# Routing three token blocks of four to their experts in grouped pieces, in an attention and mixture-of-experts layer

## The diff under test

Blocks 0 to 2 (1536 tokens, 3072 pairs of token and expert) are grouped by expert. For every pair a slot is worked out; GpSimd's indirect DMAs write the normed token rows to those slots in DRAM. The slots of an expert are cut into pieces of 512, and 13 pieces are enough for every possible routing. A plan, made on VectorE, gives for every piece its expert, its biases and the DRAM addresses. The split weights are written to DRAM (1 MB for an expert) and each pass fetches its own 1 MB into one of four buffers. A piece's rows are fetched, transposed by TensorE, split by VectorE and passed through the two layers; ScalarE copies the result with its bias, TensorE transposes it back, VectorE copies it and a DMA stores it. When all are stored, 24 indirect DMAs fetch the rows of every token, and VectorE adds them with their probabilities. Block 3 stays dense (8 passes), behind the 13 pieces; its norm and routing are spread beside the pieces. The layout of the SBUF region changes, and at the start the 6.5 MB of slots are filled with zeros by a DMA.

The core of the diff:

```diff
+SORTED_Q = T - QB
+N_SORTED = (TOPK * SORTED_Q + E * (QB - 1)) // QB
+N_PASS = N_SORTED + E
...
+for _k in range(PLAN_PARTS):
+    at_step(FIRST_STEP[-2] + 3 + _k, "plan", _k)
+at_step(FIRST_STEP[-1] + 6, "rows_turn", 0)
+at_step(N_STEPS + 11, "x_split", NB - 1)
+for _b in range(NB - 1):
+    at_step(N_STEPS + N_SORTED + (6, 8, 9)[_b], "gather", _b)
+at_step(N_STEPS + N_PASS + EXPERT_LAG + 1, "y_turn", NB - 1)
+for _t in range(N_SORTED):
+    if _t + 2 >= N_SORTED:
+        at_step(N_STEPS + _t + 2, "piece_turn", _t)
 LAST_SIDE = max(SIDE)
...
-        h_sb = place("h_sb", [P, 2, FT, QB], F32, K_AT)
-        h_hi = place("h_hi", [P, 2, FT, QB], F32R, K_AT + 2 * H_BYTES)
-        h_lo = place("h_lo", [P, 2, FT, QB], F32R, V_AT)
-        w_parts = place("w_parts", [P, E, 2, 2, F], F32R, PROBS_AT)
+        w_parts = place("w_parts", [P, W_BUFS, 2, 2, F], F32R, K_AT)
+        h_sb = place("h_sb", [P, 2, FT, QB], F32, V_AT)
+        h_hi = place("h_hi", [P, 2, FT, QB], F32R, V_AT + 2 * H_BYTES)
+        y_got = place("y_got", [P, NB - 1, TOPK, TB, D], F32, V_AT + 4 * H_BYTES)
+        x_rows = place("x_rows", [P, 2, TB * D], F32, QST_AT)
+        yT = place("yT", [P, 2, QB], F32, QST_AT + 2 * TB * D * 4)
+        y_rows = place("y_rows", [P, 2, TB, D], F32, QST_AT + 4 * TB * D * 4)
+        h_lo = place("h_lo", [P, 2, FT, QB], F32R, Q_AT)
+        w_out = place("w_out", [P, 2, 4 * F], F32, Q_AT)
+        w_halves = w_out[:].bitcast(F32R).rearrange("p b (l r f) -> p b l r f", l=2, r=2)
...
+                if 0 <= m - 3 < N_SORTED:
+
+                    t = m - 3
+                    sp.wait_ge(misc_read, MISC_USE["piece_turn", t])
+                    sp.dma_start(y_sorted[QB * t:QB * t + QB, :].rearrange("(p i) d -> p i d", i=TB),
+                                 y_rows[:, t % 2]).then_inc(y_stored[t % 2], 16)
...
+            def send_rows(j):
+
+                pool.wait_ge(slots_ready, j + 1)
+                for k in range(TOPK):
+                    for i in range(TB):
+                        nc.gpsimd.indirect_dma_start(x_sorted, bass.IndirectOffsetOnAxis(slots[:, j, k, i:i + 1].bitcast(U32), 0),
+                                                     xn[:, j % 2, i, :], None).then_inc(rows_sent[j], 16)
...
+                pool.wait_ge(w_split, 2 * e + 2)
+                nc.gpsimd.dma_start(w_dram[P * e:P * e + P, :], w_out[:, e % 2, :]).then_inc(w_stored[e % 2], 16)
+
+            def load_parts(t):
+
+                if t < 3:
+                    pool.wait_ge(ring_filled, SLOT[FIRST_STEP[-1]])
+                elif t == 3:
+                    pool.wait_ge(ring_filled, SLOT[N_STEPS])
+                else:
+                    pool.wait_ge(expert_done, t - W_BUFS + 1)
+                to = w_parts[:, t % W_BUFS].rearrange("p l r f -> p (l r f)")
+                if t < N_SORTED:
+                    nc.gpsimd.indirect_dma_start(to, None, w_dram, bass.IndirectOffsetOnAxis(w_index[:, t:t + 1].bitcast(U32), 0)
+                                                 ).then_inc(parts_in[t % W_BUFS], 16)
+                else:
+                    nc.gpsimd.dma_start(to, w_dram[P * (t - N_SORTED):P * (t - N_SORTED) + P, :]).then_inc(parts_in[t % W_BUFS], 16)
...
+            def load_rows(t):
+
+                pool.wait_ge(misc_filled, MISC_USE["rows_turn", t - 2] if t >= 2 else MISC_USE["q_operand", len(UNITS) - 1])
+                nc.gpsimd.indirect_dma_start(x_rows[:, t % 2, :], None, x_sorted.rearrange("(r k) c -> r (k c)", k=TB),
+                                             bass.IndirectOffsetOnAxis(x_index[:, t:t + 1].bitcast(U32), 0)
+                                             ).then_inc(rows_in[t % 2], 16)
+
+            pool.wait_ge(wt_read, EARLY_W)
+            pool.wait_ge(sorted_zeroed, 16)
+            send_rows(0)
+            send_rows(1)
+            pool.wait_ge(misc_read, MISC_USE["expert_weights", W_GROUPS - 1])
+            pool.wait_ge(q_ready, NB)
+            for e in range(E):
+                store_weights(e)
+            send_rows(2)
+            for b in range(NB - 1):
+                pool.wait_ge(rows_sent[b], 16 * TOPK * TB)
+            for b in range(2):
+                pool.wait_ge(w_stored[b], 16 * E // 2)
+            pool.wait_ge(x_planned, 1)
+            pool.wait_ge(w_planned, 1)
+            load_rows(0)
+            load_rows(1)
+            for t in range(W_BUFS):
+                load_parts(t)
+            for m in range(N_SORTED):
+                if m + 2 < N_SORTED:
+                    load_rows(m + 2)
+                if m >= 1:
+                    load_parts(m + 3)
+            for t in range(N_SORTED + 3, N_PASS - 2):
+                load_parts(t)
+            for b in range(2):
+                pool.wait_ge(y_stored[b], 16 * ((N_SORTED + 1 - b) // 2))
+            pool.wait_ge(y_planned, 1)
+            for b in range(NB - 1):
+                for k in range(TOPK):
+                    for i in range(TB):
+                        nc.gpsimd.indirect_dma_start(y_got[:, b, k, i, :], None, y_sorted,
+                                                     bass.IndirectOffsetOnAxis(y_index[:, b, k, i:i + 1].bitcast(U32), 0)
+                                                     ).then_inc(y_fetched[b], 16)
+                if b == 0:
+                    load_parts(N_PASS - 2)
+                    load_parts(N_PASS - 1)
+                if b == 1:
+                    send_out(0)
+            send_out(1)
+            send_out(2)
+            pool.wait_ge(out_sent, 16 * (NB - 1))
...
+                if m == 0:
+                    act.wait_ge(pv_done, N_STEPS)
+                    act.wait_ge(b_planned, 1)
+                if 0 <= m - 2 < N_SORTED:
+
+                    act.wait_ge(expert_done, m - 1)
+                    if m >= 4:
+                        act.wait_ge(misc_filled, MISC_USE["piece_turn", m - 4])
+                    nc.scalar.activation(yT[:, m % 2, :], pv[:], ACT.Identity, bias=b2_of[:, m - 2:m - 1]).then_inc(y_copied, 1)
+                if 0 <= m < N_PASS:
...
+                if what == "gather":
+                    dve.wait_ge(y_fetched[a], 16 * TOPK * TB)
+                    for k in range(TOPK):
+                        for i in range(TB):
+                            t = TB * a + i
+                            ins = nc.vector.scalar_tensor_tensor(out=x_sb[:, t, :], in0=y_got[:, a, k, i, :],
+                                                                 scalar=top_all[:, t, k:k + 1], in1=x_sb[:, t, :],
+                                                                 op0=ALU.mult, op1=ALU.add)
+                        if k == 0:
+                            step(ins)
+                    ins.then_inc(out_ready, 1)
...
+            def split_rows(t):
+
+                dve.wait_ge(misc_filled, MISC_USE["rows_turn", t])
+                nc.vector.tensor_copy(x_parts[:, t % 2, 0], misc[:]).then_inc(x_rounded, 1)
+                dve.wait_ge(x_rounded, t + 1)
+                nc.vector.tensor_tensor(x_parts[:, t % 2, 1], misc[:], x_parts[:, t % 2, 0].bitcast(F32),
+                                        ALU.subtract).then_inc(misc_read, 1)
+
+            def copy_rows(t):
+
+                dve.wait_ge(misc_filled, MISC_USE["piece_turn", t])
+                if t >= 2:
+                    dve.wait_ge(y_stored[t % 2], 16 * (t // 2))
+                nc.vector.tensor_copy(y_rows[:, t % 2], misc4).then_inc(misc_read, 1)
...
-                gated = m - EXPERT_LAG - 1
-                b, e = divmod(gated, E)
-                y_block = y_acc[:, b % 2, :]
-                if 0 <= gated < N_EXPERT:
+                gated = m - N_SORTED - EXPERT_LAG - 1
+                if m == 0:
+                    for s in range(2):
+                        dve.wait_ge(w_stored[s], 16 * E // 2)
+                if 0 <= m - 3 < N_SORTED - 2:
+                    copy_rows(m - 3)
...
+                if what == "rows_turn":
+                    pe.wait_ge(rows_in[a % 2], 16 * (a // 2 + 1))
+                    for i in range(TB):
+                        ins = turn(misc4[:, i, :], x_rows[:, a % 2, P * i:P * i + P], identf[:])
+                    ins.then_inc(misc_filled, 1)
+                if what == "piece_turn":
+                    pe.wait_ge(y_copied, a + 1)
+                    for i in range(TB):
+                        ins = turn(misc4[:, i, :], yT[:, a % 2, P * i:P * i + P], identf[:])
                     ins.then_inc(misc_filled, 1)
...
+            def first(m, half):
+                x_of = x_parts[:, m % 2] if m < N_SORTED else x_last
+                s = SLOT[N_STEPS + m] + half
+                if half == 0:
+                    pe.wait_ge(parts_in[m % W_BUFS], 16 * (m // W_BUFS + 1))
+                    if m < N_SORTED:
+                        pe.wait_ge(misc_read, MISC_USE["rows_turn", m])
+                    else:
+                        pe.wait_ge(x_split, 1)
+                pe.wait_ge(ring_drained, s - 2)
+                for k in range(2):
```

(150 more changed lines are left out.)

205 lines of the change are left out of this document (151 added, 54 removed).

## What the kernel has to compute

```python
x = x + attn(layernorm(x))
z = layernorm(x)
probs = softmax(z @ gate_w.T)                 # [2048, 8]
topk_probs, topk_idx = top_k(probs, 2)
h = gelu(w1[topk_idx] @ z + b1[topk_idx])     # 128 -> 512
y = w2[topk_idx] @ h + b2[topk_idx]           # 512 -> 128
out = x + sum(y * topk_probs, over the two)
```

## Where the time went without the edit

| what | us |
| --- | --- |
| kernel, median of 3 runs | 535.11 (534.41 to 535.4) |
| the profiled execution, its own time | 534.47 |
| the profiled execution, its span | 532.7 |
| TensorE matmuls busy in the span | 483.6 (91%) |
| ScalarE busy | 446.3 (84%) |
| VectorE busy | 317.0 (60%) |
| GpSimd busy | 56.2 (11%) |

### Its profile

How to read it: one execution, slowest core, us unless ns; L and a number is a source line. 1 busy time by engine, 2 the same in 40 slices (tenths; PEclk the granted TensorE clock), 3 DMA queues, 4 the chain that set the end, 5 groups by cost and what they waited for, 6 DMA issues and landing times.

```text
span 532.7 us, 8957 instructions
## 1 busy us (share of the span) xinstructions
PE 483.6 (91%) x3416; PEld 253.7 (48%) x3416; DVE 317.0 (60%) x704; ACT 446.3 (84%) x552; POOL 56.2 (11%) x56
## 2 busy tenths in 40 slices
PE   1976979879999998999999999999999999999995
PEld 1865222222313232221312222278888888888884
DVE  6888683586534655433332124279887768776674
ACT  1559889878898998999999999998787798878873
POOL 5110000200000006000001300195000000000000
PEclk9988999999999999999999999999999999999999
DMA  7502000000000100000000300011113112111210
GB/s 200 173 3 60 25 18 19 11 7 11 9 9 11 60 11 2 13 8 3 6 6 3 69 0 12 1 30 41 60 41 72 47 39 71 51 41 40 80 39 20
DMA packets 17739, 18.96 MB, mean 36 GB/s; under 512 B 2256, under 2 KB 11392, under 8 KB 17568
## 3 DMA queue, kind: packets, MB, share of 16 engines
q1 hardware_dynamic: 17696, 18.39, 12.8%
HBM read 15.17 MB, written 1.11 MB: 31 GB/s over the span
## 4 chain that ended last, share of the span: by engine, by line
PE 50%; ACT 23%; issue 9%; DVE 4%; ACTq 0%; DVEq 0%
ACT probs L507 22%; PE ring L1120 16%; PE pv L1137 16%; PE pv L1099 9%; PE ring L1082 5%; PE misc L920 2%; DVE probs L894 2%; PE misc L1030 1%; PE misc L1009 1%; PE misc L1019 1%; PE ring L1137 0%; DVE norm L904 0%; DVE x_sb L871 0%; DVE rs L554 0%; DVE h_lo L883 0%
## 5 line engine op out<-in xcount | busy, mean ns | idle before, releaser
L507 ACT ACTIVATE probs<-ring 128x1024 f32<-128x1024 f32 (+10 forms) x316 | 270.4, 1016 | 22.6 <-PE ring L1082 21.9
L1099 PE MATMUL pv<-probs,v_op 128*32 128x512 f32 (+11 forms) x1376 | 158.6, 533 | 10.0 <-DVE probs L894 8.6
L1082 PE MATMUL ring<-q_op,k_op 64*128 64x512 bf16 (+11 forms) x688 | 106.3, 348 | 12.6 <-ACT probs L507 6.2
L519 ACT ACTIVATE h_sb<-ring,b1T 128x512 f32<-128x512 f32 x128 | 80.8, 682 | 28.2 <-PE ring L1120 28.1
L894 DVE TENSOR_TENSOR probs<-probs,mask 128x400 f32<-128x400 f32 (+11 forms) x76 | 47.4, 645 | 84.7 <-ACT probs L507 84.5
L1082 PEld LDWEIGHTS ring<-q_op,k_op 64*128 64x128 bf16 x688 | 26.9, 93 | 140.1 <-ACT probs L507 119.5
L1120 PE MATMUL ring<-x_parts,w_parts 128*128 128x512 f32 x384 | 92.6, 390 | 0.0
L883 DVE TENSOR_TENSOR h_lo<-h_sb,h_hi 128x1024 fp32r<-128x1024 f32 x64 | 80.6, 1259 | 16.8 <-ACT h_hi L524 16.1
L1137 PE MATMUL pv<-h_hi,w_parts 128*128 128x512 f32 x248 | 82.7, 394 | 0.0
L1120 PEld LDWEIGHTS ring<-x_parts,w_parts 128*128 128x128 f32 x384 | 72.0, 188 | 15.9 <-issue 1.0
L524 ACT CAST h_hi<-h_sb 128x1024 fp32r<-128x1024 f32 x64 | 67.3, 1051 | 2.0
(11 more groups left out here) (132 smaller groups left out, 336.6 us busy)
## 6 DMA issues: line engine op xcount, KB each, us to landing
gb<-gates_dram SPq DMA_DIRECT2D x32, 256.0 KB, 3.2
raw<-in_L_ffn_w_dram SPq DMA_DIRECT2D x16, 256.0 KB, 3.0
sums<-o_sb SPq DMA_DIRECT2D x128, 16.0 KB
x_sb<-_attn_hidden_states_dram SPq DMA_DIRECT2D x4, 256.0 KB, 3.6
limrow<-limit_dram SPq DMA_DIRECT2D x1, 1024.0 KB, 8.9
out_dram<-x_sb SPq DMA_DIRECT2D x4, 256.0 KB, 2.4
wqkv<-in_L_attn_Wq_dram SPq DMA_DIRECT2D x1, 64.0 KB, 3.6
wqkv<-in_L_attn_Wk_dram SPq DMA_DIRECT2D x1, 64.0 KB, 3.4
```

Of the source, the lines that this page charges most:

```text
L507: nc.scalar.activation(to, of, ACT.Exp).then_inc(ring_drained, 1)
L519: ins = nc.scalar.activation(h_sb[:, m % 2, f, :], ring[:, s % 3, k, :], ACT.Gelu_apprx_tanh, bias=b1T[:, FT * (m % E) + f:FT * (m % E) + ...
L1082: ins = nc.tensor.matmul(to, k_op[rows, 2 * g + c, P * kt:P * kt + P], q_op[rows, u % 2, c, c0:QB], start=True, stop=True, tile_position=( ...
L1099: ins = nc.tensor.matmul(pv[32 * k:32 * k + 32, c0:QB], v_op[:, kt, col:col + 32], probs[:, n % 3, k, c0:QB], start=(kt == 0), stop=(kt == ...
```

## Forecast, written ahead of the run

TensorE alone was taken to set the pace behind attention: 138 us of pieces and dense passes against 175 saves 37, with 10 given back, so 535 - 37 + 10 = 508 us, range 497 to 526.

## Measured

The edit saved 4.1% of the run time.

| | median us | runs |
| --- | --- | --- |
| before | 534.76 | 534.12 to 535.4 (4 runs) |
| changed | 512.43 | 512.29 to 513.82 (4 runs) |

The ratio is 0.9588, with a 95% interval of 0.9567 to 0.9609: 22.3 us faster. The profiled execution of the changed kernel took 512.29 us with a span of 510.6.

A forecast was written before the change was run, and what follows sets the result against it.

The forecast's parts named there:

- TensorE paces the pieces, and the other engines and the DMAs fit beside it: Expert pieces: TensorE 7.2 us each; ScalarE about 5.5, VectorE 4.4 plus one; DMA 1.5 MB at 218 GB/s should hold.
- the forecast's slow case: Expert work: row fetches reach only some 130 GB/s, a piece takes 11.5 us, total about 590; chance of slower 0.05.
- A pass takes 5.45 us, and the 32 passes fill 348.3 to 524 us: Expert passes before the change: two layers of 2.72 us each; 32 passes take 175 us, removing 24 saves 131.
- A set of four transposes costs 0.89 us, so a piece costs 7.2: Each piece: 5.45 us of matmuls plus two transpose sets of 0.89 us on TensorE; 13 pieces take 94 us.
- 2 us for the start of the pieces and 3 for stalls among them: Behind attention: allowances of 2 us for starting the pieces and 3 us for stalls among them, given back from the saving.
- A dense pass takes 5.45 us behind the pieces: Last block, behind the pieces: eight dense passes priced at 44 us together.
- Two us lost in attention: Attention, ahead of the expert passes: an allowance of 2 us given back from the saving.
- The 24 gathers fit beside the dense passes if one costs about 1.2 us, and the end loses 3: Kernel end: GpSimd gathers run beside 44 us of dense passes, some 15 gone before the last piece's store; 3 us lost.

## Afterwards

### Why the prediction was right, and which of its steps missed

The main cause of the gain is the number of passes. 32 passes over 512 tokens became 21 (13 pieces of routed tokens and 8 dense passes), and from the first expert matmul to the start of the last pass the time fell from 173.4 to 139.0 us. With 16 pieces instead of 13 the kernel took 531.21 us (one run), 18.8 more: 6.3 for each, close to the 6.40 us of a steady piece in the trace. The forecast said 508 us, the kernel takes 512.43, and that they lie this close is in part luck: several steps missed, in both directions.

- **TensorE paces the pieces, and the other engines and the DMAs fit beside it.** Right in the steady pieces, where layers and transposes stand end to end in the chain of waits. The DMAs moved 206 GB/s from 343 to 456 us, and 240 in the steady pieces from 366 to 412, without a wait of TensorE for weights or rows. The 130 GB/s of the forecast's slow case, which would have paced the pieces by the DMAs, did not come. With three of every four transposes left out a steady piece took 5.74 us with the same bytes, so the DMAs did not hold it at 6.40. The step is less true where VectorE also does the last block's norm and routing: the same kernel as a whole won 4.3 us of a possible 8.6.
- **A pass takes 5.45 us, and the 32 passes fill 348.3 to 524 us.** The pass is right, the start was misread: the first expert matmul is at 344.34, and 348.33 is the second pass. With the small jobs that stand among them the 32 passes took about 4 us more than the 175 from which the forecast took its saving.
- **A set of four transposes costs 0.89 us, so a piece costs 7.2.** Missed, on the safe side. The 0.89 was read from the output projection, four float32 matmuls that count as eight records; a set of transposes is four records and takes 0.44, and a row of it, `401.34 0.44 PE misc L920 x4`, stood in the same chain of waits before the change. A piece is 6.40, and the 26 sets were priced 11.7 us too high.
- **2 us for the start of the pieces and 3 for stalls among them.** Too low: 13 pieces took 90.5 us, 7.3 more than 13 x 6.40. The first three alone took 3.4 too much (two waits of 1.8 us for VectorE's split of the next rows, the second behind the last block's division, which itself waited for a DMA; and a first layer of 4.30 us instead of 2.74, at a granted clock of 0.66), and one late wait for VectorE cost 2.0. With the transposes, the forecast had 99 us for what took 90.5.
- **A dense pass takes 5.45 us behind the pieces.** A steady one did, but seven took 48.5 us instead of 38.1. They also carry the gates, the bias and the transposes of the last pieces, and one waited 4.1 us for weights whose fetch stood behind eight gathers on GpSimd, with another 1.6 us at a lower clock after it.
- **Two us lost in attention.** None were: the first expert matmul came at 343.5 us instead of 344.3.
- **The 24 gathers fit beside the dense passes if one costs about 1.2 us, and the end loses 3.** This is the step that missed most. The forecast let the gathers start when the last piece is stored, some 15 us into the dense passes. The store landed after 16.4 us, but the first gather went out after 22.2, because in GpSimd's order a weight fetch that waits for TensorE stands ahead of it. A gather's issue took 1.23 us, but the gap of 0.30 us to the next made it about 1.5, and GpSimd's two weight fetches and a store stood among the gathers. The last of 24 was issued at 493.74 and landed at 496.2. From the last pass to the last store 16.6 us went by instead of 12.3. Then came what no row of before could show: 11.4 us from the last issue to the end of the span, where it had been 2.8. The end lost 13.0 us in all and not 3. With the three block stores, and the wait for them, moved from GpSimd to SyncE and nothing else changed, the span ended 3.0 us behind the last issue and the kernel took 503.31 us. No run puts the gathers ahead of that fetch, so what their late start costs is not shown.

By stretches of the span the forecast and the traces compare so:

| stretch | forecast, us saved | measured, us saved |
| --- | --- | --- |
| up to the first expert matmul | -2 | 0.8 |
| from there to the start of the last pass | 32 (37 less 5 for start and stalls) | 34.3 |
| from there to the end | -3 | -13.0 |
| together | 27 | 22.1 |

In the middle stretch the errors cancelled: the transposes were too dear and the passes of before 4 us too short, the dense passes were 10.4 us too cheap and the start and stalls 2.3. What is left over is the end, 10 us too cheap.

The gathers and not TensorE's late weights set the end: with these weights fetched early the kernel took 511.36 us, hardly less than 512.43, though its last pass started 5.3 us earlier; with 16 of the 24 gathers left out as well it took 504.30.

The gathers' time from issue to landing, 2.5 us for 64 KB, is close to what the Trainium skill gives for a DMA issued from GpSimd ("DMA: Bandwidth & Descriptors", section "Anatomy of one DMA — SWDGE (gpsimd) path"): about 2.0 us fixed plus the bytes at 436 GB/s, an estimate of 2.15 us. For 1 MB the same rule makes an estimate of 4.4 us. The trace agrees for the stores of the weights (4.2 us), and shows more, 5.4, for their fetches, which ran beside other DMAs.

The same page of the Trainium skill (section "SWDGE vs HWDGE vs iDMA") says that a DMA into a float32r destination always casts, and that a cast needs a DMA issued from GpSimd. The split weights are float32r, and each pass fetches them by GpSimd. No run here tries another engine for them.

### What to carry to other kernels

Move a store that nothing forces onto GpSimd to another engine when it would be among the last DMAs of the kernel, and look at the end of the span; here three such stores cost about 8 us behind the last visible instruction. Weigh a routing by pieces by the passes that it leaves, spare ones among them, since each spare piece costs as much as a full one, and then read the end of the kernel by itself, where row-by-row gathers run one behind another on GpSimd and start only after what stands ahead of them in its order. A wait called "issue" names no releaser: look for it in another engine's timeline. Price a set of transposes by a row of transposes, not by a row of matmuls that has twice the instructions.

### What the runs showed of the hardware

- The span ran on for 7.0 to 8.7 us behind the last DMA traffic when GpSimd had issued a block store 0.3 us before the last store of all: 10.0 to 11.8 us lay between the last issue and the end in the change and in four kernels that kept those stores (weights fetched early, 16 gathers left out, 16 pieces, one transpose of four). It was 3.0 when SyncE issued them and 2.8 before the change. It stayed with the last gather 21.5 us ahead of the last such store. What happens in that time, and whether it hangs on the stores or on GpSimd's final wait for them, which moved to SyncE with them, stays open.
- An indirect DMA of 128 rows took GpSimd 0.94 to 1.92 us to issue, with 0.30 us between two, and more bytes did not make it longer: the fetch of 1 MB took 1.02 us on average to issue, that of 64 KB 1.23.
- After waits of 1.8 to 4.1 us TensorE's next 12 matmuls took 4.3 to 5.5 us instead of 2.7 to 3.0 in several places of these kernels, though not after each such wait: the granted clock was at 1.2 GHz, and not 2.4, for a part of them or for all. It was 0.66 from 357.9 to 362.2 us in the change, behind the second wait of 1.8 us, and 0.50 from 473.0 to 478.5 with the stores by SyncE, behind a wait of 3.7.
